# Seven-product gate/up step: block columns by token group, 512-column matmuls, one PSUM bank per accumulator, natural rows of x queued later

### What is the reference?

```python
# layer 0: causal convolution along L = 1024, one filter per head, u masked by length
kernel = 2 * Re(sum_n Cs[h, n] * exp(dtA[h, n] * l))
y = conv(u * mask, kernel) + u * mask * D[:, None]
x = x + y * mask
# layer 1: gated MLP with low-rank adapters picked per batch entry
# hidden 1024, F = 2752, rank 16, 32 entries of 64 tokens = 2048 tokens
gate = x @ W_gate.T + 0.5 * (x @ A_gate[r].T) @ B_gate[r].T
up   = x @ W_up.T   + 0.5 * (x @ A_up[r].T)   @ B_up[r].T
act  = silu(gate) * up
down = act @ W_down.T + 0.5 * (act @ A_down[r].T) @ B_down[r].T
x = x + down
```

### What was edited?

The two block columns are now the two groups of 512 tokens. A product runs once a tile, with matmuls of 512 columns, and each accumulator has a bank of its own (P5 and P3 share one in turn, as do P1 and P6, P7 and P4). The evacuations become one instruction for both groups. The rest rows use 512-column matmuls too; the low-rank matmuls stay at 256 columns. The operand quarters are laid out in 8 KB for both groups, their order of preparation before and between the passes is another, and T2 of the first pass is computed as T3 + B11. The last tile's evacuations are placed otherwise among the first down loads. The natural rows of head quarters 1 to 3 are queued one by one ahead of or among the later Toeplitz groups instead of all after the first.

```diff
@@ queue of SyncE
             for h in range(HG):
                 toeplitz(h, h)
-            for q in range(1, HQ):
-                rows_in(q)
...
             toeplitz_group(1)
+            rows_in(1)
             for q in range(1, HQ):
                 toeplitz_group(2 * q)
                 if q + 1 < HQ:
                     reversed_in(q + 1)
+                    rows_in(q + 1)
                 x1_store(q - 1)
@@ banks
-        def wide_of(n, x):
-            i = n % FT % 2
-            return ps[4 * i + 2 * GRP[x]], ps[4 * i + 2 * GRP[x] + 1]
+        def banks(n):
+            i = 4 * (n % FT % 2)
+            return {"P5": ps[i], "P3": ps[i], "P1": ps[i + 1], "P6": ps[i + 1], "P7": ps[i + 2], "P4": ps[i + 2], "P2": ps[i + 3]}
+        def low_pair(n):
+            return pair[2 * (n % FT % 2)]
+        def high_pair(n):
+            return pair[2 * (n % FT % 2) + 1]
@@ TensorE
-                def product(p, x):
-                    i = GRP[x]
+                def product(p):
                     slot, k0 = STATIONARY[p]
-                    q = MOVING[p]
-                    a, b = wide_of(n, x)
-                    out = {"P1": half(a, 1), "P6": half(a, 1), "P5": half(a, 0), "P3": half(a, 0),
-                           "P2": half(b, 1), "P7": half(b, 0), "P4": half(b, 0)}[p]
+                    q, out = MOVING[p], at_bank[p]
...
+                    if p in ("P1", "P2", "P5", "P7"):
+                        freed = {"P1": s_v, "P2": s_c2, "P5": s_c12, "P7": s_c2}[p]
+                        if f >= 2:
+                            pe.wait_ge(freed, n - 1)
...
                     if p == "P6":
-                        pe.wait_ge(s_c1, 2 * n + i + 1)
+                        pe.wait_ge(s_c1, n + 1)
                     if p == "P4":
-                        pe.wait_ge(s_d, 2 * n + i + 1)
-                    if p == "P3":
-                        pe.wait_ge(s_v, 2 * n + i + 1)
+                        pe.wait_ge(s_d, n + 1)
                     for k in range(4):
...
-                        last = passes(out, w[0][:, at], w[1][:, at], x_tile(u, x, q, True, k),
-                                      x_tile(u, x, q, False, k), k == 0 and p in ("P1", "P2"))
+                        last = passes(out, w[0][:, at], w[1][:, at], x_tile(q, True, k), x_tile(q, False, k),
+                                      k == 0 and p in ("P1", "P2", "P5", "P7"))
...
                 for p in PRODUCTS:
-                    for x in "AB":
-                        product(p, x)
+                    product(p)
@@ rest rows
-                for g in range(2):
-                    last = block_of(u, x, ps[5 + 2 * i], g, 2)
+                for k in range(C):
+                    q = block_col(x, k)
+                    last = passes(ps[6 + i], tile(whi, 2, k), tile(wlo, 2, k), x_tile(q, True, k % 4),
+                                  x_tile(q, False, k % 4), k == 0)
@@ ScalarE and VectorE, one instruction for both groups
-                copy(cc[i][:, :], wide_of(n, x)[0][:, :]).then_inc(s_c1, 1)
+                copy(cc[:, :].rearrange("p (a n) -> p a n", a=2), low_pair(n)[:, :, :]).then_inc(s_c1, 1)
...
-                V.tensor_tensor(gq[i][:, 0:512], cc[i][:, :], wide_of(n, x)[1][:, :], ALU.add).then_inc(s_d, 1)
+                V.tensor_tensor(gq[:, 0:2 * T].rearrange("p (a n) -> p a n", a=2),
+                                cc[:, :].rearrange("p (a n) -> p a n", a=2), high_pair(n)[:, :, :], ALU.add).then_inc(s_d, 1)
@@ VectorE before the first tile
+            for i, (what, q) in enumerate(((x_lo, "B11"), (x_lo, "B21"), (x_form, "T1"), (x_lo, "T1"))):
+                what(0, q, "pre")
+                for k in range(3):
+                    evacuate(h0 + 2 + 3 * i + k)
+            for q in ("B11", "B21"):
+                x_lo(0, q, "post")
+            w_lo("wl", 0)
+            x_lo(0, "B22")
+            x_form(0, "T1", "post")
+            x_form(0, "T3")
+            x_lo(0, "B12")
+            x_form(0, "T2")
+            x_form(0, "T4")
```

More of the change, by code:

```diff
@@ L84, with last_part, xsplit, xform @@
 UNIT = order_of_units()
[L86 to L102, removed]
+XSPLIT = ([("B11", "pre"), ("B21", "pre"), ("T1", "pre"), ("B11", "post"), ("B21", "post"), ("B22", "all"), ("B12", "all"),
+           ("T1", "post"), ("T3", "all"), ("T2", "all"), ("T4", "all")],
+          [(q, "all") for q in ("B11", "B21", "B12", "B22", "T1", "T3", "T2", "T4")])
+XFORM = ([("T1", "pre"), ("T1", "post"), ("T3", "all"), ("T2", "all"), ("T4", "all")], [(q, "all") for q in TS])
+def last_part(u, q):
+    return "post" if u == 0 and q in ("B11", "B21", "T1") else "all"
+def xsplit(u, q, part=None):
+    return u * len(XSPLIT[0]) + XSPLIT[u].index((q, part or last_part(u, q))) + 1
+def xform(u, q, part=None):
+    return u * len(XFORM[0]) + XFORM[u].index((q, part or last_part(u, q))) + 1
 RAW_OF = {"agA0": 0, "agA1": 1, "wl": 0, "agB0": 1, "agB1": 0}
@@ L142, in raw_loads @@
         if u:
-            order += [("b22", "A"), ("b22", "B")]
+            order += [("b22", u)]
         for n in range(FT * u, FT * (u + 1)):
@@ L228, in build @@
         X0 = XT0 + 60 * KB
[L229 to L234, removed]
+        QB = 8 * KB
+        XLO = X0 + 7 * QB
+        xhi = place("xhi", X0, [7, 2 * KB], F32R)
+        xlo = place("xlo", XLO, [7, 2 * KB], F32R)
+        xraw = place("xraw", XLO, [7, 2 * KB])
+        assert XLO + 7 * QB <= ARENA
         loraw = place("loraw", XT0, [KB])
@@ L245, in build @@
         ST, S0 = XT0 + 32 * KB, XT0 + 48 * KB
[L246 to L252, removed]
+        gq = place("gq", ST, [3 * T])
+        up = place("up", ST + 6 * KB, [2 * T])
+        cc = place("cc", ST + 10 * KB, [2 * T])
+        vv = place("vv", ST + 14 * KB, [T])
         s13 = place("s13", S0, [KB])
@@ L270, in build @@
         tt = [place(f"tt{i}", at, [L]) for i, at in enumerate(
-            [X0 + QB * k for k in (1, 2, 3, 4)] + [XLO + QB * k for k in (4, 6)] + [W0 + 8 * KB, W0 + 20 * KB])]
-        xr = [place("xr0", XLO + 7 * QB + 9 * KB, [G, C, HT]), place("xr1", XLO, [G, C, HT])]
+            [X0 + 4 * QB + 4 * KB * k for k in range(6)] + [W0 + 8 * KB, W0 + 20 * KB])]
+        xr = [place("xr0", XLO + 9 * KB, [G, C, HT]), place("xr1", XLO + 4 * QB, [G, C, HT])]
         class Region:
@@ L290, in build @@
         eki = keep.take("eki", [2 * H], I32)
-        assert keep.at <= X0 + 7 * QB
-        one = Region(X0 + 7 * QB)
+        assert keep.at <= X0 + QB
+        one = Region(X0 + QB)
         tb = {n: one.take("tb_" + n, [HG, 2 * NA]) for n in ("p", "k", "f", "g", "f3", "q", "m", "tr")}
@@ L295, in build @@
         ksb = one.take("ksb", [HG, NA])
-        assert one.at <= X0 + 14 * QB
-        two = Region(XLO + 7 * QB)
+        assert one.at <= X0 + 4 * QB
+        two = Region(XLO)
         wide = ("z", "ek", "er", "ep", "ang", "angk", "trig")
@@ L301, in build @@
             "u1", "u2", "u3", "u4", "rden", "cr", "ci", "c1", "c2")}
-        assert two.at <= XLO + 7 * QB + 9 * KB
-        ps = [ctx.enter_context(nc.psum_tensor(f"ps{i}", [P, 512], F32)) for i in range(8)]
+        assert two.at <= XLO + 9 * KB
+        pair = [ctx.enter_context(nc.psum_tensor(f"ps{i}", [P, 2, 512], F32)) for i in range(4)]
+        ps = [pair[i // 2][:, i % 2, :] for i in range(8)]
         def sem(name):
@@ L330, in build @@
         s_raw = [sem(f"s_raw{i}") for i in range(4)]
-        s_lora = [sem(f"s_lora{i}") for i in range(2)]
+        s_lora = sem("s_lora")
         s_whi = sem("s_whi")
@@ L336, in build @@
         s_s24 = sem("s_s24")
-        s_xld = {x + q: sem("s_xld" + x + q) for x in "AB" for q in ("B11", "B21", "B12")}
+        s_xld = {q: sem("s_xld" + q) for q in ("B11", "B21", "B12")}
         s_xform = sem("s_xform")
@@ L355, in build @@
         s_mul = sem("s_mul")
-        s_ast = [sem(f"s_ast{i}") for i in range(2)]
+        s_ast = sem("s_ast")
         s_dn = sem("s_dn")
@@ L384, in quad_view @@
         def quad_view(x):
-            return x.rearrange("p (h c n) -> p h c n", h=HQ, c=4)
+            return x.rearrange("p (h c n) -> p h c n", h=2 * HQ, c=4)
         def part_of(x, part):
[L389 to L395, removed]
-            if q == "B12":
[L397 to L413, removed]
@@ L415, in x_tile, with x_in, x_source @@
-        def x_tile(u, x, q, hi, c):
-            return quad_view(x_split(u, x, q, hi))[:, :, c, :]
+            if part == "all":
+                return quad_view(x)
+            v = x.rearrange("p (g h n) -> p g h n", g=2, h=HQ)
+            return v[:, :, 0:HQ - 1] if part == "pre" else v[:, :, HQ - 1:HQ]
+        def x_in(u, q):
+            return b12raw[:, :] if q == "B12" else b22raw[:, :] if q == "B22" else xraw[:, QUAD[q], :]
+        def x_source(u, q, part):
+            if u or q in TS:
+                return part_of(x_in(u, q), part)
+            g, c0 = 2 * (int(q[2]) - 1), 4 * (int(q[1]) - 1)
+            if part == "all":
```

(151 more changed lines are left out.)

421 lines of the change are left out of this document (186 added, 235 removed).

### What does the profiler show before the change?

One profiled execution on the slowest core, in us unless ns is written; L12 is line 12 of the kernel. 1 busy time (PEld: TensorE's weight loads), 2 busy tenths in 40 slices (PEclk: granted clock), 3 DMA queues, 4 the chain that ended last, 5 costly groups with the idle time before them and its releaser, 6 DMA issues.

```text
span 1775.1 us, 29053 instructions
## 1 busy us (share of the span) xinstructions
PE 1677.6 (95%) x11848; PEld 1588.3 (89%) x11848; DVE 957.0 (54%) x1424; ACT 592.3 (33%) x825; POOL 109.5 (6%) x169
## 2 busy tenths in 40 slices
PE   1699979999999999799999999999899999999999
PEld 1599979999999999799999999999788888888887
DVE  6255566666666666686666666666424524424422
ACT  2122243333333333353333333334323323323321
POOL 4300064400000000000000000000000000000000
PEclk9899989999999999899999999999999999999999
DMA  8989687732222222532222222325546746746642
GB/s 304 379 297 336 210 267 216 223 98 96 96 95 96 96 96 96 169 103 98 96 97 97 97 97 97 97 97 176 172 133 196 207 126 201 205 125 205 198 130 66
DMA packets 159784, 278.95 MB, mean 157 GB/s; under 512 B 58435, under 2 KB 75651, under 8 KB 159107
## 3 DMA queue, kind: packets, MB, share of 16 engines
q1 hardware_dynamic: 106146, 234.19, 40.9%
q0 software_dynamic: 13440, 25.86, 4.8%
q10 hardware_dynamic: 40064, 17.04, 3.5%
HBM read 237.26 MB, written 65.31 MB: 170 GB/s over the span
## 4 chain that ended last, share of the span: by engine, by line
PE 85%; DMA 6%; DVE 5%; ACT 2%; issue 1%; SPq 0%; DVEq 0%; ACTq 0%
PE ps L785 79%; PE ps L770 7%; DMA tt<-k_pad 2%; DMA k_pad<-ksb 1%; DMA draw<-act_keep 1%; ACT whi L984 1%; DVE wlo L1512 1%; DMA x_keep<-xt 1%; DMA raw<-a_gu_sel 1%; DVE xlo L1512 1%; DVE xraw L1512 1%; DMA xraw<-x_keep 1%; ACT xhi L984 0%; DMA act_keep<-rsg 0%; DMA raw<-a_down_sel 0%
## 5 line engine op out<-in xcount | busy, mean ns | idle before, releaser
L785 PE MATMUL ps<-xhi,whi 128*128 128x256 f32 x2112 | 603.0, 286 | 21.2 <-DVE wlo L1512 6.6
L785 PE MATMUL ps<-xlo,whi 128*128 128x256 f32 x2112 | 602.1, 285 | 0.0
L785 PE MATMUL ps<-xhi,wlo 128*128 128x256 f32 x2112 | 602.0, 285 | 0.0
L785 PEld LDWEIGHTS ps<-xhi,whi 128*128 128x128 f32 x2112 | 410.3, 194 | 22.1 <-issue 8.8
L984 ACT ACTIVATE whi<-raw 128x1024 fp32r<-128x1024 f32 (+3 forms) x202 | 198.3, 981 | 637.9 <-PE ps L785 602.6
L785 PEld LDWEIGHTS ps<-xlo,whi 128*128 128x128 f32 x2112 | 410.3, 194 | 0.0
L785 PEld LDWEIGHTS ps<-xhi,wlo 128*128 128x128 f32 x2112 | 410.0, 194 | 0.0
L1512 DVE TENSOR_TENSOR wlo<-raw,whi 128x1024 fp32r<-128x1024 f32 (+1 forms) x190 | 220.0, 1158 | 332.0 <-ACT whi L984 331.7
L785 PE MATMUL ps<-dhi,whi 128*128 128x512 f32 (+2 forms) x760 | 289.2, 381 | 8.3 <-DVE wlo L1512 4.6
L785 PE MATMUL ps<-dlo,whi 128*128 128x512 f32 (+2 forms) x760 | 287.5, 378 | 0.0
L785 PE MATMUL ps<-dhi,wlo 128*128 128x512 f32 (+2 forms) x760 | 287.2, 378 | 0.0
(11 more groups left out here) (190 smaller groups left out, 1802.3 us busy)
## 6 DMA issues: line engine op xcount, KB each, us to landing
raw<-wgu SPq DMA_DIRECT2D x84, 512.0 KB, 5.0
tt<-k_pad SPq DMA_DIRECT2D x64, 512.0 KB, 7.7
raw<-wd SPq DMA_DIRECT2D x64, 512.0 KB, 3.7
loraw<-bgu_sel SPq DMA_DIRECT2D x168, 128.0 KB, 2.8
act_keep<-up SPq DMA_DIRECT2D x84, 256.0 KB, 2.1
draw<-act_keep SPq DMA_DIRECT2D x84, 256.0 KB, 6.9
bgu_sel<-bgu POOLq DMA_DIRECT2D x32, 336.0 KB, 7.7
raw<-wd SPq DMA_DIRECT2D x32, 320.0 KB, 3.0
```

Of the source, the lines that this page charges most:

```text
L785: return nc.tensor.matmul(out, w, x, start=start, stop=stop, skip_group_check=True)
```

### What were the times without the change?

| | before |
|---|---|
| time, median of 3 runs | 1775.48 us (1772.08 to 1779.71) |
| time of the profiled execution | 1776.81 us |
| its span | 1775.1 us, granted TensorE clock 0.985 |
| TensorE busy | 1677.6 us, 95% |
| VectorE busy | 957.0 us, 54% |
| ScalarE busy | 592.3 us, 33% |
| chain that ended last | TensorE 85%, DMA 6%, VectorE 5%, ScalarE 2% |
| loads of natural rows, `xt<-xt`, from 35 to 160 us | 3 of 2048.0 KB, median 31.5 us to landing |
| TensorE busy from 217 to 274 us, before the first tile | 43.47 of 57.00 us |
| TensorE busy from 705 to 790 us, between the passes | 71.69 of 85.00 us |

### What was predicted before the run?

The prediction took TensorE to set the time wherever the change acts. From 1775.5 us it took 44 for wide matmuls and 9 for later natural rows and added 1 for the edges: 1723 us, range 1710 to 1740.

### What happened to the run time?

Run time went down by 1.6%.

The kernel after took 1744.8 us (median of 4 runs, 1743.59 to 1748.72), beside 1773.78 us for the kernel before in the same measurement. The ratio is 0.9836, 95% interval 0.9819 to 0.9853: faster by 1.6%, where the forecast was 3.0% (1723 against 1775.5 us). The profiled execution spans 1743.3 us, 31.8 us less than before, at a mean granted clock of 0.979 against 0.985.

The account below looks back on a forecast made before the run.

Parts of the forecast that it names:

- Wide matmuls: Products and rest rows: 3624 pairs of 256-column matmuls joined into 512-column ones, 0.012 us saved per pair, about 44 us.
- No new wait inside a pass: Inside the passes: VectorE and ScalarE have slack with fewer, wider instructions, so TensorE gets no new wait there.
- Natural rows queued later: Convolution: later loads free some 12 us of TensorE's 17.1 us Toeplitz wait, 3 us given back in later waits.
- Edges between the stages: Between stages: about 3.6 us more VectorE work after the convolution, but PE order asks for operands later; 1 us lost.
- The other side: Products: 1024-wide evacuations too late for P6 and P4, 1 us each in 42 tiles, 84 us, so 1807 us; slower 0.02.

### Why was the prediction wrong?

The main cause of the measured gain is the width of the matmuls: 1.06 us less in each of 42 tiles, 44.5 us, and about 1.2 us more in the rest rows by the same price. With the matmuls alone made narrow again the kernel took 1786.8 us, 42.0 us more than the 1744.8 us of the change, and a tile 22.08 us as before. The change as a whole gave only about 29 us because the waits of TensorE at the edges of the stages grew by 15.3 us (from 33.5 to 48.8 us), matmuls behind waits ran more often at the lower clock (some 5.6 us, an estimate from the two traces), and the later queueing of the natural rows gave less than forecast.

- Wide matmuls, forecast 44 us: right. Two matmuls of 256 columns cost 0.240 us, one of 512 columns 0.228 us in the down stage, where the price was read, and 0.227 us in the gate/up step. The Trainium skill ("TensorE: Matmul & The Clock Gate", Back-to-back issue gap) puts a fixed 2.5 ns on each matmul beside its columns, for the gap without the share of the weight loads. By that the pairs would have given 3624 x 2.5 ns, an estimate of 9 us; this trace, in which every matmul has its own weight load, shows 12 to 13 ns a pair, and that decides.
- No new wait inside a pass, with evacuations twice as wide: right. VectorE's mean instruction for `d` went from 688 to 1221 ns, and TensorE waits for none from 300 to 680 us.
- Natural rows queued later, forecast 12 us back and 3 us lost, so 9 us: wrong in size. The wait of 17.05 us went, but waits of 2.03, 6.74 and 5.39 us came, and the waits in the convolution fell by 4.4 us. With the loads put back the convolution took 176.2 us instead of 173.5 and the kernel 1749.99 us, 5.2 us more than with the change; in the trace the waits before the first tile were 3.1 us longer too, which the forecast did not connect with the loads and no run explains. The forecast itself had worked out that the later stretch would be asked for 390 GB/s, more than the 375 it had seen, but priced that at 3 us, and it gave no working for the 12 us. The 6.3 MB were moved within a stage whose queues already carried 311 to 375 GB/s, so most of the wait moved with them.
- Edges between the stages, forecast 1 us lost: this is the step that failed. Their waits grew by 15.3 us: 6.2 before the first tile, 6.2 between the passes, 2.9 into the down stage; and between the passes the lower clock took an estimated 3.8 us more. The forecast counted 3.6 us of extra work for VectorE and assumed that TensorE would ask for it later. VectorE's busy time from 217 to 274 us did not grow (39.21 us before, 38.08 after), but TensorE's waits there did. The forecast followed none of the chains of single pieces behind which TensorE waits, and looked at none of the orders in which ScalarE and VectorE take their work there.
- What the runs showed of these edges. Between the passes TensorE stood 9.84 us in front of P4, named after `d`, VectorE's addition that reads the accumulator before P4 may overwrite it. With `d` alone put ahead of the preparation of T1 the next wait grew from 3.8 to 14.3 us, and the kernel took 1742.7 us, which is no gain beyond the spread. VectorE's chain from the landing of B11 on sets the start of the pass: it forms the operands T1, T3, T2 and T4 from the loaded blocks, and then splits B21, which overwrites what the forms read. With the form of T3, 2048 columns wide, taken out of it that wait was 12.2 us. At the last tile P6 waited 8.2 us because `c1`, ScalarE's copy of the accumulator that P6 overwrites, stood behind four splits of activations; put back, 6.5 us of waiting were left, 4.0 of them behind the load of the down adapters, and the kernel took 1742.6 us, again no gain beyond the spread. Why the edge before the first tile grew by 6.2 us is open in the main: TensorE there waits for a split that stands behind three VectorE instructions of 2048 columns, 10.2 us from the landing of the store against 4.7 before, but another order took 3.8 us off that wait, 1.6 us off all waits there and nothing off the time (1745.2 us).
- The clock had no term in the forecast. The estimate above for it rests on the two traces and on no run of its own.
- The other side (evacuations too late for P6 and P4 in every tile, 1807 us) did not come. Single tiles do wait so, where something else is queued in front: `c1` 2.7 us in the first tile and 8.2 us in the last, `d` 9.8 us between the passes. The kernel before had such waits too, of 2.0 us in its first tile and 6.2 us between the passes.

### What carries over to other kernels?

Price a change of shape inside a stage from the distance of two starts of that shape anywhere in the trace; here that was right within 5% (44 us forecast, 45.7 us found). Then go through the edges of the stages on their own: a unit twice as large is ready later, and a step that was hidden can become a wait. Before moving an instruction to kill a wait, follow the chain behind the next one: two edge waits here were 8.2 and 9.8 us, and without them the edges were 0.8 and 1.1 us shorter in the traces, and the time no shorter than the spread of the runs allows to tell. Add up what the matmuls behind a wait cost too, and not only the waits: with `d` moved, the waits between the passes grew by 2.3 us in sum while the edge became 1.1 us shorter.

### What did the runs show of the hardware?

After the wait of 9.84 us between the passes TensorE restarts at the lower clock. The timeline of the kernel after, at this restart:

```profile
709.44 0.80 PE L769 MATMUL ps<-xhi,whi 128*128 128x512 f32 x1 [9.84 <-DVE gq L1607]
710.03 0.63 PE L769 MATMUL ps<-xlo,whi 128*128 128x512 f32 x1
710.46 0.63 PE L769 MATMUL ps<-xhi,wlo 128*128 128x512 f32 x1
```

The granted clock is 0.50 from 709.44 to 714.70 us. The second and third start are 0.43 us apart, which is 512 columns at 1.2 GHz, where 0.227 us (30 steps from 500.02 to 506.82 us) is the distance at 2.4 GHz. Twelve matmuls in a row are that slow, and cost 12 x 0.2 = 2.4 us on top of the wait. The kernel before restarts in the same way after its 6.15 us wait there (256-column starts 0.21 us apart in place of 0.12, for 23 matmuls, 2.3 us). The difference lies in how often it happens: between the passes the kernel before has two such stretches of matmuls (behind waits of 6.15 and 4.50 us), the kernel after four (behind 9.84, 3.78, 2.49 and 3.46 us), and the estimate for all of them is 4.4 against 8.2 us. The four waits of 0.92 us in the down stage cost nothing of this kind: the granted clock is 1.00 from 1230 to 1740 us in the kernel after.

At full clock the part of a step that does not depend on the columns is the same for both widths in this kernel, where each matmul has its own weight load: 0.120 us less 256 columns at 2.4 GHz (0.1067 us) is 13 ns, and 0.227 us less 512 columns (0.2133 us) is 13 ns.
